# Last-edge table read in layer one's second half, and the residual placed behind the masks

## The edit

The table is now written in steps 0 to 48, two pairs a step (four scatters), and read in steps 49 to 97, two pairs a step (four reads). The indices come from the resident `cols_all` through small copies on GpSimd (`idx_put`, `idx_get`), and what was read is copied a step later into columns 14 and 15 of `cols_all` (`save_rows`), from where it is loaded with the other edge columns in layer two. Layer two has no table reads, and its gather of sums stands between the two messages. On VectorE the residual add stands behind the carry and the masks, in all steps.

```diff
--- before.py
+++ after.py
@@ -553,7 +553,10 @@
         etab = sb("etab", [64, 4, 2 * P], BF16)
         ecol = sb("ecol", [P, 4, 16])
         ecol_i = ecol[:, :, :].bitcast(I32)
-        idx_sum = sb("idx_sum", [P, 2, 2], I32)
+        idx_put = sb("idx_put", [P, 2, 2, 4], I32)
+        idx_get = sb("idx_get", [P, 2, 2, 2], I32)
+        idx_got = sb("idx_got", [P, 2, 2, 2], I32)
+        idx_ready, rows_saved = sem("idx_ready"), sem("rows_saved")
         same_dst = sb("same_dst", [P, 2, 2, P])
         prod = sb("prod", [P, 2, W])
         half = sb("half", [P, W // 2])
@@ -602,6 +605,10 @@
                     step(4 * i + r, r, 1)
             for g in range(PAIRS - 6, PAIRS):
                 step(g, g % 4, 1)
+            second_layer(eng, step)
+
+        def second_layer(eng, step):
+
             step(PAIRS, PAIRS % 4, 2)
             for g in range(PAIRS + 1, PAIRS + 6):
                 step(g, g % 4, 2)
@@ -684,8 +691,10 @@
                         if first_sums(g):
                             waits(sp, "sp", (carry_done, carried_to(2 * e - 1, layer)))
                         waits(sp, "sp", (masks_ready, e), (h_ready, e), (wexp_done, 2 * e))
-                        waits(sp, "sp", (table_scattered, 32 * e) if layer == 1 else (table_read, 32 * (e - PAIRS)),
-                              (table_loaded, 16 * (e + 3)), (cols_loaded, 16 * (e + 3)))
+                        waits(sp, "sp", (table_loaded, 16 * (e + 3)), (cols_loaded, 16 * (e + 3)))
+                        if known(g) and g == PAIRS + 1:
+
+                            waits(sp, "sp", (rows_saved, PAIRS // 2))
                         load_edges(e + 3, er + 3, layer)
                     if known(g) and g == GROUPS:
                         store_sums(2 * PAIRS - 2, 0, 2)
@@ -694,7 +703,7 @@
                 def load_two(g):
 
                     waits(sp, "sp", (carry_done, 2 * PAIRS - 1), (wexp_done, 2 * PAIRS), (dst_spread, PAIRS),
-                          (table_scattered, 32 * PAIRS))
+                          (rows_saved, 3))
                     for n in range(3):
                         waits(sp, "sp", (table_loaded, 16 * (PAIRS + n)), (cols_loaded, 16 * (PAIRS + n)))
                         load_edges(PAIRS + n, PAIRS + n, 2)
@@ -724,56 +733,89 @@
                         pool.indirect_dma_start(out=xe[:, er % 2, u, :], out_offset=None, in_=x,
                                                 in_offset=at(ecol_i[:, er % 4, 6 + u:7 + u])).then_inc(xe_gathered, 16)
 
+                HALF = PAIRS // 2
+
                 def scatter_table(e, er):
 
-                    waits(pool, "pool", (table_scattered, 32 * e))
-                    for u in range(2):
-                        pool.indirect_dma_start(out=last_edge_of, out_offset=at(ecol_i[:, er % 4, 8 + u:9 + u]),
-                                                in_=ecol_i[:, er % 4, 10 + u:11 + u], in_offset=None,
-                                                bounds_check=N - 1, oob_is_err=False).then_inc(table_scattered, 16)
+                    waits(pool, "pool", (table_scattered, 64 * e), (idx_ready, e))
+                    G.tensor_copy(idx_put[:, er % 2, :, :], cols_all_i[:, bass.ds(2 * e, 2), 8:12]).then_inc(idx_ready, 1)
+                    waits(pool, "pool", (idx_ready, e + 1))
+                    for pair in range(2):
+                        for u in range(2):
+                            pool.indirect_dma_start(out=last_edge_of, out_offset=at(idx_put[:, er % 2, pair, u:u + 1]),
+                                                    in_=idx_put[:, er % 2, pair, 2 + u:3 + u], in_offset=None,
+                                                    bounds_check=N - 1, oob_is_err=False).then_inc(table_scattered, 16)
+
+                def save_rows(e, er):
+
+                    n = e - HALF
+                    waits(pool, "pool", (table_read, 64 * n))
+                    G.tensor_copy(cols_all_i[:, bass.ds(2 * n - 2, 2), 14:16], idx_got[:, (er - 1) % 2, :, :]).then_inc(rows_saved, 1)
 
                 def read_table(e, er):
 
+                    n = e - HALF
+                    waits(pool, "pool", (rows_saved, n - 1), (idx_ready, e))
+                    G.tensor_copy(idx_get[:, er % 2, :, :], cols_all_i[:, bass.ds(2 * n, 2), 6:8]).then_inc(idx_ready, 1)
+                    waits(pool, "pool", (idx_ready, e + 1), (table_read, 64 * n))
+                    for pair in range(2):
+                        for u in range(2):
+                            pool.indirect_dma_start(out=idx_got[:, er % 2, pair, u:u + 1], out_offset=None, in_=last_edge_of,
+                                                    in_offset=at(idx_get[:, er % 2, pair, u:u + 1])).then_inc(table_read, 16)
+
+                def gather_sum1(e, er):
+
                     n = e - PAIRS
-                    waits(pool, "pool", (cols_loaded, 16 * (e + 1)), (sum1_gathered, 32 * (n - 1)), (table_read, 32 * n))
-                    for u in range(2):
-                        pool.indirect_dma_start(out=idx_sum[:, er % 2, u:u + 1], out_offset=None, in_=last_edge_of,
-                                                in_offset=at(ecol_i[:, er % 4, 6 + u:7 + u])).then_inc(table_read, 16)
-
-                def gather_sum1(e, er):
-
-                    n = e - PAIRS
-                    waits(pool, "pool", (table_read, 32 * (n + 1)), (psrc_loaded, 16 * (n + 1)), (sum1_gathered, 32 * n))
+                    waits(pool, "pool", (cols_loaded, 16 * (e + 1)), (psrc_loaded, 16 * (n + 1)), (sum1_gathered, 32 * n))
                     for u in range(2):
                         pool.indirect_dma_start(out=h1in[:, er % 2, u, :], out_offset=None, in_=sum1,
-                                                in_offset=at(idx_sum[:, er % 2, u:u + 1]),
+                                                in_offset=at(ecol_i[:, er % 4, 14 + u:15 + u]),
                                                 compute_op=ALU.add).then_inc(sum1_gathered, 16)
 
                 gather_x(0, 0)
                 gather_x(1, 1)
 
-                def step(g, r, layer):
+                def step(g, r, layer, reading=None):
                     e, er = pair_at(g, layer), r if layer == 1 else r - 1
+                    if known(g):
+                        reading = g >= HALF
+                    if known(g) and g == HALF:
+
+                        waits(pool, "pool", (table_scattered, 32 * PAIRS))
                     if known(g) and g == PAIRS:
-
-                        waits(pool, "pool", (table_scattered, 32 * PAIRS), (sums_stored, 16 * PAIRS))
-                        read_table(PAIRS, PAIRS)
+                        save_rows(g, r)
+
+                        waits(pool, "pool", (sums_stored, 16 * PAIRS))
                         gather_sum1(PAIRS, PAIRS)
-                        read_table(PAIRS + 1, PAIRS + 1)
                         gather_sum1(PAIRS + 1, PAIRS + 1)
                         return
-                    if layer == 2 and next_pair(g, 2):
-                        read_table(e + 2, er + 2)
                     message(e, er, 0)
                     if layer == 1:
                         if next_pair(g, 2):
                             gather_x(e + 2, er + 2)
-                        scatter_table(e, er)
+                        if not reading:
+                            scatter_table(e, er)
+                        else:
+                            if not known(g) or g > HALF:
+                                save_rows(e, er)
+                            read_table(e, er)
+                    elif next_pair(g, 2):
+                        gather_sum1(e + 2, er + 2)
                     message(e, er, 1)
-                    if layer == 2 and next_pair(g, 2):
-                        gather_sum1(e + 2, er + 2)
-
-                all_steps(pool, step)
+
+                for g in range(4):
+                    step(g, g, 1)
+                with pool.Fori(1, HALF // 4) as i:
+                    for r in range(4):
+                        step(4 * i + r, r, 1, False)
+                for g in range(HALF // 4 * 4, HALF // 4 * 4 + 4):
+                    step(g, g % 4, 1)
+                with pool.Fori(HALF // 4 + 1, PAIRS // 4 - 1) as i:
+                    for r in range(4):
+                        step(4 * i + r, r, 1, True)
+                for g in range(PAIRS - 6, PAIRS):
+                    step(g, g % 4, 1)
+                second_layer(pool, step)
 
             @block.vector
             def _(dve):
@@ -869,17 +911,17 @@
                         hT_low_part(g + 1)
                     if has_pair(g):
                         product(e, 1)
-                    if has_nodes(g):
-
-                        waits(dve, "dve", (mm2_done, g + 1))
-                        x_g = x_sb[:, r, :, :].rearrange("p q d -> p (q d)")
-                        V.tensor_tensor(x_g, psum[2][:, :], x_g, op=ALU.add).then_inc(res_ready, 1)
                     if known(g) and g == PAIRS:
                         carry(PAIRS - 1, PAIRS - 1, 1)
```

(5 more changed lines are left out.)

## What the kernel has to compute

```python
def rgcn_layer(x, src, dst, edge_type, W, root, bias):
    xj = x[src]
    out0 = x @ root + bias
    def body(out, inputs):
        r, Wr = inputs
        mask = (edge_type == r).astype(x.dtype)
        s = segment_sum(xj * mask[:, None], dst, num_segments=N)
        cnt = segment_sum(mask, dst, num_segments=N)
        h = s / jnp.maximum(cnt, 1.0)[:, None]
        hb = h.reshape(N, 64, 4)
        return out + jnp.einsum('nbi,bio->nbo', hb, Wr).reshape(N, d), None
    out, _ = jax.lax.scan(body, out0, (jnp.arange(R), W))
    return out

h = jnp.maximum(_layernorm(x), 0.0)
h = relu(rgcn_layer(h, src, dst, edge_type, W1, root1, bias1))
return x + rgcn_layer(h, src, dst, edge_type, W2, root2, bias2)
```

## Where the time went without the edit

| | before |
| --- | --- |
| median of 3 runs | 3046.16 us |
| profiled execution: its time / its span | 3044.13 us / 3042.4 us |
| busy over the span: PE, DVE, POOL, ACT | 87%, 74%, 72%, 55% |
| layer one, starts of POOL's first `half` in two steps | 812.27 and 824.81 us |
| 400 to 1300 us (layer one): POOL `half` waits for DVE `prod` | 189.9 us in 71 waits |
| 400 to 1300 us: longest wait that ends PE's idle time | `banks` L1031 for ACT `o1T_hi`, 10.6 us in 67 waits |
| 1500 to 2450 us (layer two): ACT `h_scaled` waits for the DMA of `h1in` | 198.7 us in 86 waits |

### Profiler output for the unedited kernel

How to read it: one execution, slowest core, us unless ns; L and a number is a source line. 1 busy time by engine, 2 the same in 40 slices (tenths; PEclk the granted TensorE clock), 3 DMA queues, 4 the chain that set the end, 5 groups by cost and what they waited for, 6 DMA issues and landing times. The chain is left out here.

```text
span 3042.4 us, 68061 instructions
## 1 busy us (share of the span) xinstructions
PE 2661.7 (87%) x15844; PEld 2058.5 (68%) x16089; DVE 2262.7 (74%) x3605; ACT 1683.1 (55%) x3431; POOL 2203.1 (72%) x2209
## 2 busy tenths in 40 slices
PE   0199999999999999997999999989998968888886
PEld 0177777777777777775666666666666648888886
DVE  6677777777777777775888788878887856666665
ACT  0166666666666666664555555545555536666664
POOL 7366666666666666665888888888888868888886
PEclk9999999999999999998999999999999979999999
DMA  0344444444444444444666566655555545555553
GB/s 20 101 147 150 148 148 148 148 152 151 148 149 150 151 151 151 151 145 130 175 172 176 167 172 172 172 167 170 171 169 171 171 126 185 186 188 186 188 186 129
DMA packets 333159, 474.54 MB, mean 156 GB/s; under 512 B 72742, under 2 KB 263569, under 8 KB 332714
## 3 DMA queue, kind: packets, MB, share of 16 engines
q1 hardware_dynamic: 264114, 374.12, 37.0%
q0 software_dynamic: 68992, 99.82, 13.6%
HBM read 265.45 MB, written 209.94 MB: 156 GB/s over the span
## 5 line engine op out<-in xcount | busy, mean ns | idle before, releaser
L715 POOL TENSOR_TENSOR half<-prod 128x512 f32<-128x512 f32 x392 | 503.7, 1285 | 299.3 <-DVE prod L814 274.7
L814 DVE TENSOR_TENSOR prod<-banks,h_scaled 128x1024 f32<-128x1024 f32 x392 | 477.6, 1218 | 258.1 <-PE banks L1045 171.5
L912 ACT ACTIVATE hn<-x_sb,nnmr,nrstd 128x256 f32<-128x256 f32 x784 | 406.7, 598 | 0.8 <-DVE nnmr L801 0.8
L939 ACT ACTIVATE sums<-banks 128x256 f32<-128x256 f32 x392 | 148.7, 379 | 397.7 <-DVE msg L823 389.8
L718 POOL TENSOR_TENSOR msg<-half 128x256 f32<-128x256 f32 x392 | 287.6, 734 | 98.3 <-POOL half L715 95.1
L748 POOL DMA_INDIRECT h1in<-sum,idx_sum x196 | 305.7, 1560 | 54.4 <-issue 49.3
L1064 PE MATMUL banks<-msg,same_dst 128*128 128x256 f32 x784 | 255.3, 407 | 82.9 <-DVE same_dst L831 72.7
L846 DVE SCALAR_TENSOR_TENSOR o1T_lo<-banks,o1T_hi 128x1024 fp32r<-128x1024 f32 x196 | 240.0, 1224 | 96.5 <-ACT o1T_hi L931 96.5
L1025 PE MATMUL banks<-hT_hi,root_hi 128*128 128x512 f32 x784 | 284.0, 443 | 1.1 <-DVE hT_lo L838 1.1
L786 DVE BATCH_NORM_STATS2 nbn<-x_sb 128x6 f32<-128x512 f32 x392 | 259.9, 704 | 19.4 <-DMA x_sb<-in_x 13.5
L724 POOL DMA_INDIRECT xe<-in_x,ecol x196 | 192.0, 979 | 102.3 <-issue 61.5
(11 more groups left out here) (172 smaller groups left out, 6186.4 us busy)
## 6 DMA issues: line engine op xcount, KB each, us to landing
x_sb<-in_x SPq DMA_DIRECT2D x196, 512.0 KB
out<-x_sb SPq DMA_DIRECT2D x196, 512.0 KB
sum<-sums SPq DMA_DIRECT2D x196, 256.0 KB
p_src<-psrc_out SPq DMA_DIRECT2D x98, 256.0 KB
h1in<-p_src SPq DMA_DIRECT2D x98, 256.0 KB
s1d<-sum SPq DMA_DIRECT2D x98, 256.0 KB, 2.9
s2d<-sum SPq DMA_DIRECT2D x98, 256.0 KB
etab<-edge_table SPq DMA_DIRECT2D x196, 32.0 KB
```

The costliest lines, as they stand in the source:

```text
L715: G.tensor_tensor(half[:, :], prod[:, u, 0:2 * D], prod[:, u, 2 * D:4 * D], op=ALU.add).then_inc(half_ready, 1)
L814: V.tensor_tensor(prod[:, u, :].rearrange("p (i b o) -> p i b o", o=DB, i=DB), psum[3][:, :].rearrange("p (i b o) -> p i b o", o=DB, i=DB) ...
L912: last = A(hn[:, q, :], x_sb[:, r % 4, q, :], ACT.Relu, scale=nrstd[:, q:q + 1], bias=nnmr[:, q:q + 1])
```

## Timing with the edit

Run time went up by 1.8%.

The kernel after takes 3101.84 us (median of 4 runs, 3099.84 to 3102.7) against 3045.46 us for the kernel before in the same job (4 runs): ratio 1.0184, 95% interval 1.0167 to 1.0202. It is 56 us slower.

A forecast was written before the change was run, and what follows sets the result against it. Before, TensorE bounds layer one and GpSimd layer two; after, GpSimd bounds layer one and TensorE layer two. Layer two saves 71 us, its start 6, layer one costs 31: 3046 - 71 - 6 + 31 = 3000 us, range 2972 to 3035.

The forecast's parts named there:

- GpSimd takes over in layer one, 31 us more: Layer one: GpSimd's steps of 12.77 and 12.95 us both pass 12.54 us, adding 31 us.
- the price of a copy: Layer one, first half, GpSimd: one index copy costs 0.20 + 0.16 us in place of a 0.30 us gap.
- Layer two goes to 10.25 us a step, 71 us less: Layer two: without table reads GpSimd falls to about 8.4 us, TensorE binds; 0.73 x 98 = 71 us less.
- Masks ahead of the residual, TensorE's wait for them mostly goes: Layer two: masks ahead of the 1.21 us residual mostly remove TensorE's mask wait of 0.77 us a step.
- VectorE at 8.87 us busy a step: Layer two: VectorE, 8.87 us busy plus waits on ScalarE, comes close behind TensorE's 9.95 us busy.
- The start of layer two, 6 us less: Start of layer two: no table read before its first gathers, about 6 us less.
- The other side: Slower case: layer one +49 us from GpSimd waits and copies, layer two held at 10.7 us; 3093 us, slower 0.09.

## Looking back

### Why the prediction was wrong

**The main cause.** The kernel became 56 us slower because layer one lost 61 us and layer two, where the gain was to come from, gave back only 3 us. In layer one GpSimd had 2.66 us of slack a step and was given 3.3 us more: 2.6 us of transfers, which just fit, and about 0.7 us of a copy and a wait behind it, of which the forecast priced 0.06 us in the first half. The small copy writes the indices and the very next instruction, an indirect transfer, waits for that copy: it starts 0.90 us (writes) or 0.82 us (reads) after the copy's end. With the copies moved ahead of the first message of the step, and everything else as in the change, that gap was 0.30 us for the writes (0.15 us for the reads), a layer-one step went from 13.17 to 12.55 us, and the kernel took 3041.9 instead of 3101.8 us: 60 us, the whole loss. The missing gain of layer two is the larger part of the distance to the forecast: of the 102 us between the forecast 3000 and the measured 3101.8 us, some 30 us lie in layer one and more than 70 us in layer two.

**"GpSimd takes over in layer one, 31 us more": right mechanism, the term mis-sized by half.** GpSimd did become the limit, back to back at 13.17 us a step, and layer one grew by 61 us. The step that failed is the price of a copy, "0.20 + 0.16 us". It was read in the third block, where a transfer follows a copy by 0.16 us. That transfer does not wait for that copy: the copy writes the indices of a later one. The same two instructions with a true dependency stand 0.8 to 0.9 us apart. The rest of the sum was sound, even a little high: with the copies moved ahead the steps were at 12.58 and 12.51 us, below the forecast 12.77 and 12.95 us.

**"Layer two goes to 10.25 us a step, 71 us less": wrong, and the larger miss.** It stayed at 10.99 us. That GpSimd would stop being the limit was right: its idle time moved in front of its gather (213.8 us between 1550 and 2450 us). The step that failed is what then binds: the forecast took TensorE's busy time of 9.95 us and small gaps, its wait for the masks (0.77 us a step) being gone. With the table move alone a step took 10.68 us, a gain of 33 us in layer two. TensorE's busy time was as forecast, 742.5 of 800 us or 9.9 us a step, and it waited 0.8 us for the masks and for hardly anything else: removing 2.6 us of work from the limiting engine was worth 0.3 us, since TensorE with that wait stood 0.3 us lower. Moving the residual then took the wait away, and a chain through three engines took its place and lengthened the step again, to 10.99 us.

**"Masks ahead of the residual, TensorE's wait for them mostly goes": true, and worth less than nothing.** The wait did vanish (2.9 us in the 800 us from 1600 to 2400 us). The residual behind the masks stands ahead of the next product and carry, and ScalarE's save of the sums and TensorE's transposes wait for that carry. In the kernel before with the residual move alone TensorE waited at the transposes instead, and the kernel took 3059.4 against 3044.0 us; on top of the moved table the same move cost 29 us (3072.5 to 3101.8 us). In layer one it changed next to nothing (1228.0 against 1229.8 us), as forecast: there TensorE is busy for 889 of the 900 us from 400 to 1300 us, also before the move.

**What the sum of busy time did not show on VectorE.** The forecast put VectorE at 8.87 us busy a step. In layer two of the kernel after it was busy 704 of 800 us, 9.7 us a step, since `nnmr`, an operation on 4 columns that took 0.16 us before, took 0.94 us: it now falls beside `half`, GpSimd's first sum of the products, which had stood beside other operations. Making `nnmr` by a reciprocal, which leaves the mean out of the result and is not held up, gave 21 us. Moving the first carry ahead of the product gave 2 us alone, which is within the noise; both together gave 37 us. So the carry chain and VectorE's own load stand at nearly the same height, and relieving either one exposes the other.

**"The start of layer two, 6 us less": about right.** From residual to residual the changeover took 24.3 instead of 28.1 us, and 22.6 us with the table move alone.

**The other side was named, and too lightly weighed.** The sentence on the slower outcome had both halves of it in direction, and came to 3093 us: 0.5 us more a step in layer one than counted (measured: 0.3 us) and VectorE's chain holding layer two at 10.7 us (measured: 10.99 us). That the total came within 9 us of the measured one is in part luck, one term being too high and the other too low. With 0.09 for slower it was priced as an accident. Two terms of the sum that each rest on a margin of a few tenths of a microsecond a step cannot carry a chance of 0.87.

**What stays open.** With carry and `nnmr` both relieved a step of layer two still takes 10.60 us. TensorE then waits for `o1T_hi`, an operand that ScalarE makes behind the deviation, and the deviation waits for VectorE's statistics (116.5 us in 800 us); ScalarE also waits for the gathered rows (147.6 us). Which of them holds the step was not tried. Nor was a residual placed behind the next step's carry.

### What to carry to other kernels

When an engine takes over work, price each new instruction from a pair that has the same dependency, not only the same two operations: a transfer that waits for the copy right in front of it started 0.5 to 0.7 us later than one whose indices were ready, and moving the copy ahead of the step's first message won it all back. Before moving an operation out of one wait, follow what its new place delays for a full turn of the loop; the 1.2 us residual cost in both places that were tried, ahead of the masks and behind them. And when the limiting engine is relieved, look for the next limit among the chains, not among the busy sums: the busy sums promised 0.7 us and more, and the next limit lay 0.3 us below. TensorE's busy time and the wait that the relief does not touch, 9.95 + 0.77 = 10.7 us, both in the trace of before, give the 10.68 us that the table move alone reached.

### What the runs showed of the hardware

- **An indirect transfer behind a fresh wait.** Behind another transfer GpSimd starts the next after 0.30 us, also when its indices were copied some microseconds before, and behind a copy that it does not wait for after 0.15 us (48 reads of the kernel with the copies moved ahead). If it waits for the copy right in front of it, it starts 0.90 us (49 writes) or 0.82 us (49 reads) after the copy's end. A tensor operation that waits for the tensor operation right in front of it (`msg` behind `half`) starts after 0.25 us.
- **A tiny VectorE operation that GpSimd holds up.** Over the timeline of layer two after the change (1550 to 2450 us), `nnmr` took 0.96 us on average in the 81 steps of 82 where `half` ran beside it, up to 1.73 us, and ended with it (0.03 us behind it); before the change it never met `half` there and took 0.16 us. The Trainium skill, page "SBUF — State Buffer", section "SBUF: two separate sides", says that VectorE and GpSimd share one pair of SBUF ports as an exclusive lock for operations with two SBUF inputs or in a two-port mode. The trace agrees for the form with two tensors, and the form with one tensor was held up just so (1.05 us on average in 77 steps beside `half`). The page "VectorE: DVE Perf Modes" of the Trainium skill, section "What auto-detection actually checks", lets an operation whose single source and whose destination are in SBUF take the two-port mode if their outermost dimensions are even or equal, which fits that run. The reciprocal on the same 4 columns, also with one source in SBUF, kept its 0.18 us in 80 steps beside `half`; no run here shows why.
- **Recorded times on GpSimd.** The `half` behind the gather that adds onto `h1in` is recorded at 1.88 us, the other at 1.30 us, with or without the held-up `nnmr`: its start lies 0.57 us before the end of the gather in front. Behind the table's transfers, which add nothing, it is recorded at 1.31 us and starts at their end.
